# All engines' orders anew, w_in sent ahead of x of pair 2, and waits put in another order or taken once

### What does this kernel compute?

```python
def _layer_norm(x, gamma, beta, eps=1e-05):
    mean = jnp.mean(x, axis=(-2, -1), keepdims=True)
    var = jnp.mean(jnp.square(x - mean), axis=(-2, -1), keepdims=True)
    return (x - mean) * jax.lax.rsqrt(var + eps) * gamma + beta

h = _noise_encoding(t, E)
h = jax.nn.silu(h @ W1 + b1)
h = h @ W2 + b2
scale = (h @ Wsc + bsc)[:, None, :]
shift = (h @ Wsh + bsh)[:, None, :]
out = jax.nn.silu(scale * _layer_norm(x, gamma, beta) + shift)
out = out @ W_in + b_in
out = jax.nn.silu(scale * _layer_norm(out, gamma, beta) + shift)
out = out @ W_out + b_out
return out + x
```

### Which lines change?

w_in is sent ahead of x of pair 2 on the DMA queue. The lists of calls of all engines, the tables that count them, the banks of the products and the columns of each stats(i) are in a new order. Waits for things that stay true (constants and weights loaded, paddings set) are taken once in an engine's list and no longer in each function, and in functions with several waits their order is changed. The squares get 32 buffers where they had 4, and the wait for an old one is gone. Branches of the program that its tables did not use are deleted. The operations, their shapes and their counts stay as they are. The diff, cut to the start of each list and to examples of the waits:

```diff
-PRODUCTS = (('Y', 0, 1, 0, 2, 0), ('Y', 0, 0, 0, 2, 1), ('Y', 1, 0, 0, 2, 3), ('Y', 1, 1, 0, 2, 2), ('Y', 2, 1, 0, 2,
-    4), ('Y', 2, 0, 0, 2, 0), ('O', 0, 1, 0, 2, 1), ('O', 0, 0, 0, 2, 3), ('Y', 3, 0, 0, 2, 2), ('Y', 3, 1, 0, 2, 3),
...
+PRODUCTS = (('Y', 0, 0, 0, 2, 0), ('Y', 0, 1, 0, 2, 1), ('Y', 1, 0, 0, 2, 2), ('Y', 1, 1, 0, 2, 3), ('Y', 2, 1, 0, 2,
+    4), ('Y', 2, 0, 0, 2, 1), ('O', 0, 0, 0, 2, 0), ('O', 0, 1, 0, 2, 2), ('Y', 3, 1, 0, 2, 3), ('Y', 3, 0, 0, 2, 0),
...
-STATS = ((('mean1', 0),), (('var1', 0),), (('mean1', 1),), (('var1', 1),), (('mean1', 2),), (('var1', 2),), (('mean2',
-    0), ('mean1', 3)), (('mean2', 1),), (('vars', 0), ('var1', 3)), (('mean1', 4),), (('vars', 1), ('mean2', 2),
-    ('var1', 4)), (('vars', 2), ('mean2', 3), ('mean1', 5)), (('vars', 3), ('var1', 5), ('mean2', 4)), (('vars', 4),
-    ('mean2', 5)), (('vars', 5), ('mean2', 6)), (('vars', 6), ('mean2', 7)), (('vars', 7),))
...
+STATS = ((('mean1', 0),), (('var1', 0),), (('mean1', 1),), (('var1', 1),), (('mean1', 2),), (('mean2', 0), ('var1',
+    2)), (('mean1', 3),), (('var1', 3),), (('vars', 0), ('mean2', 1)), (('mean1', 4), ('vars', 1)), (('var1', 4),
+    ('mean2', 2)), (('vars', 2), ('mean2', 3), ('mean1', 5)), (('var1', 5), ('vars', 3), ('mean2', 4)), (('vars', 4),
+    ('mean2', 5)), (('vars', 5), ('mean2', 6)), (('mean2', 7), ('vars', 6)), (('vars', 7),))
...
-N_SQUARES = 4
+N_SQUARES = 4 * NP
...
             sp.dma_start(beta_sb[:], beta).then_inc(beta_in, 16)
-            sp.dma_start(x_sb[:, 2], x[2]).then_inc(x_in[2, 0], 16)
             sp.dma_start(win_sb[:], w_in).then_inc(win_in, 16)
-            sp.dma_start(x_sb[:, 3], x[3]).then_inc(x_in[3, 0], 16)
-            sp.dma_start(x_sb[:, 4], x[4]).then_inc(x_in[4, 0], 16)
+            sp.dma_start(x_sb[:, 2], x[2]).then_inc(x_in[2], 16)
+            sp.dma_start(x_sb[:, 3], x[3]).then_inc(x_in[3], 16)
...
             power(0)
             centre1(0, 1)
+            pool.wait_ge(gamma_in, 16)
             weigh_gamma(0, 1)
+            power(1)
+            pool.wait_ge(beta_in, 16)
             weigh_beta(0, 1)
-            power(1)
             centre1(1, 1)
             weigh_gamma(1, 1)
             weigh_beta(1, 1)
...
             def square2(p, c, b):
                 i = SQUARES.index((p, c, b))
-                act.wait_ge(eps_set, 1)
                 act.wait_ge(shift2_ready, count(SHIFTED, p))
                 act.wait_ge(y_mm, count(Y_DONE, (p, c)))
-                if i >= N_SQUARES:
-                    act.wait_ge(squared, i - N_SQUARES + 1)
...
             copy_beta()
+            act.wait_ge(cond_ready, 1)
             activate1(0, 0, 0)
             activate1(0, 0, 1)
+            activate1(0, 1, 1)
             activate1(0, 1, 0)
-            activate1(0, 1, 1)
             sum_w_in(0)
+            sum_w_in(1)
             activate1(1, 0, 0)
-            sum_w_in(1)
             activate1(1, 0, 1)
             activate1(1, 1, 0)
             activate1(1, 1, 1)
+            act.wait_ge(eps_set, 1)
+            square2(0, 1, 1)
             square2(0, 1, 0)
             square2(0, 0, 0)
-            square2(0, 1, 1)
             square2(0, 0, 1)
-            square2(1, 0, 1)
             activate1(2, 0, 0)
             activate1(2, 1, 0)
+            activate1(2, 0, 1)
             activate1(2, 1, 1)
-            activate1(2, 0, 1)
...
             def add_b2():
+                dve.wait_ge(h2_mm, 1)
                 dve.wait_ge(pads_set, 2)
-                dve.wait_ge(const_in, 16)
-                dve.wait_ge(h2_mm, 1)
...
             def normalise2(p, b):
-                dve.wait_ge(beta_ps_ready, 1)
                 await_rstd(dve, "2", p)
...
             add_b_cond()
+            weigh_beta(1, 0, 0, 2)
+            bn_stats1(2, 0)
             bn_stats1(2, 1)
-            bn_stats1(2, 0)
+            aggregate1(2, 0)
+            bn_stats1(3, 0)
             aggregate1(2, 1)
-            aggregate1(2, 0)
-            weigh_beta(1, 0, 0, 2)
+            bn_stats1(3, 1)
+            deviation(2)
+            dve.wait_ge(wsum_ready, C)
+            weigh_rowsum0(0)
+            spread1(2, 0)
+            spread1(2, 1)
+            weigh_rowsum1(0)
             negate_mean(2)
-            deviation(2)
+            bn_stats1(4, 1)
+            stats1_variance(2)
+            dve.wait_ge(b_in_c_ready, 1)
+            mean_shift2(0)
+            aggregate1(3, 1)
+            aggregate1(3, 0)
             weigh_gamma(2, 0, 0, 2)
-            spread1(2, 1)
-            spread1(2, 0)
-            bn_stats1(3, 1)
-            bn_stats1(3, 0)
-            weigh_rowsum0(0)
-            aggregate1(3, 0)
-            aggregate1(3, 1)
-            weigh_rowsum1(0)
-            stats1_variance(2)
-            bn_stats1(4, 1)
-            mean_shift2(0)
             deviation(3)
-            bn_stats1(4, 0)
+            bn_stats1(5, 1)
             weigh_rowsum0(1)
-            aggregate1(4, 1)
+            spread1(3, 1)
             spread1(3, 0)
             weigh_rowsum1(1)
             negate_mean(3)
-            spread1(3, 1)
-            bn_stats1(5, 1)
+            weigh_beta(2, 0, 0, 2)
+            stats1_variance(3)
+            weight2(0, 1, 1)
+            dve.wait_ge(beta_ps_ready, 1)
+            add_beta(2, 1)
+            weight2(0, 1, 0)
+            variance2(0)
             mean_shift2(1)
-            weigh_beta(2, 0, 0, 2)
-            variance2(0)
-            add_beta(2, 1)
-            stats1_variance(3)
-            weight2(0, 1, 0)
-            weight2(0, 1, 1)
             bn_stats1(5, 0)
+            aggregate1(4, 1)
+            weight2(0, 0, 1)
+            weight2(0, 0, 0)
+            aggregate1(5, 1)
+            normalise2(0, 1)
+            normalise2(0, 0)
+            bn_stats1(4, 0)
+            weight2(1, 0, 1)
+            aggregate1(5, 0)
+            weight2(1, 0, 0)
             aggregate1(4, 0)
-            weight2(0, 0, 0)
-            aggregate1(5, 0)
...
             def layer1(p, c, k):
 
+                pe.wait_ge(act1_ready, count(ACT1, *[(p, b, k) for b in range(BP)]))
                 if k == 0:
                     bank_free(("Y", p, c, 0, BP))
-                if ("Y", p, c, 0, BP) == PRODUCTS[0][:5] and k == 0:
-                    pe.wait_ge(win_in, 16)
-                pe.wait_ge(act1_ready, count(ACT1, *[(p, b, k) for b in range(BP)]))
...
             def layer2(p, c, k):
 
+                pe.wait_ge(act2_ready, count(ACT2, *[(p, b, k) for b in range(BP)]))
                 if k == 0:
                     bank_free(("O", p, c, 0, BP))
-                if k == 0:
-                    pe.wait_ge(wout_in, 16)
-                pe.wait_ge(act2_ready, count(ACT2, *[(p, b, k) for b in range(BP)]))
...
             warm(5)
             stats(2)
             cond_rows_begin()
+            stats(3)
             cond_rows_end()
-            stats(3)
             conditioning()
             warm(4)
+            pe.wait_ge(win_in, 16)
+            layer1_half(0, 0, 0, 0)
             layer1_half(0, 1, 0, 0)
-            layer1_half(0, 0, 0, 0)
-            stats(4)
             layer1_half(0, 1, 0, 1)
             layer1_half(0, 0, 0, 1)
             layer1_half(0, 1, 1, 0)
+            stats(4)
+            layer1_half(0, 0, 1, 0)
             layer1_half(0, 1, 1, 1)
-            layer1_half(0, 0, 1, 0)
             stats(5)
             layer1_half(0, 0, 1, 1)
             stats(6)
             layer1(1, 0, 0)
+            layer1(1, 1, 0)
+            stats(7)
+            layer1(1, 1, 1)
+            stats(8)
             layer1(1, 0, 1)
-            stats(7)
-            stats(8)
-            layer1(1, 1, 0)
-            layer1(1, 1, 1)
             layer1(2, 1, 0)
             layer1(2, 0, 0)
+            layer1(2, 1, 1)
+            layer1(2, 0, 1)
+            pe.wait_ge(wout_in, 16)
+            layer2(0, 0, 0)
             stats(9)
-            layer1(2, 0, 1)
-            layer1(2, 1, 1)
+            layer2(0, 1, 0)
+            layer2(0, 0, 1)
+            layer2(0, 1, 1)
+            layer1(3, 1, 0)
             stats(10)
-            layer2(0, 1, 0)
-            layer2(0, 1, 1)
-            layer2(0, 0, 0)
-            layer2(0, 0, 1)
             layer1(3, 0, 0)
```

More of the change, by code:

```diff
@@ L98 @@
 LEASED = ACCUMULATORS - 1
-SUMMED_BY_DVE = tuple(p for p in range(NP) if p not in SUMMED_BY_ACT)
 STAT_OF = {column: i for i, columns in enumerate(STATS) for column in columns}
@@ L194, in build @@
         gamma_in, beta_in = sem("gamma_in"), sem("beta_in")
-        x_in = {(p, b): sem(f"x_in{p}_{b}") for p in range(NP) for b in (range(BP) if p in BY_BATCH else (0,))}
+        x_in = [sem(f"x_in{p}") for p in range(NP)]
         out_done = sem("out_done")
@@ L276, in await_rstd @@
             engine.wait_ge(rstd_ready, 1 + POWER_OF[layer, GROUP_OF[p] if layer == "1" else p])
-        def await_x(engine, p, b=None):
-            for i in range(BP) if p in BY_BATCH and b is None else (b,) if p in BY_BATCH else (0,):
```

(229 more changed lines are left out.)

262 lines of the change are left out of this document (104 added, 158 removed), and 10 rows, old and new, of the table PRODUCTS.

### Where does the old version spend its time?

One profiled execution on the slowest core, in us unless ns is written; L12 is line 12 of the kernel. 1 busy time (PEld: TensorE's weight loads), 2 busy tenths in 40 slices (PEclk: granted clock), 3 DMA queues, 4 the chain that ended last, 5 costly groups with the idle time before them and its releaser, 6 DMA issues.

```text
span 78.1 us, 1304 instructions
## 1 busy us (share of the span) xinstructions
PE 71.6 (92%) x281; PEld 36.9 (47%) x281; DVE 63.6 (81%) x188; ACT 56.6 (72%) x177; POOL 44.0 (56%) x54
## 2 busy tenths in 40 slices
PE   4999788898979999999999999999999999999950
PEld 1367546486453544435345444435453445654320
DVE  1095699999999999999998989993899999319560
ACT  4211603798999999999999999999999998700000
POOL 6000078996879999999997999999030120000000
PEclk9999999999999999999999999999999999999997
DMA  1699999999900000033030030070000035602844
GB/s 19 247 436 399 429 396 403 415 402 410 350 27 4 0 0 0 0 134 131 3 138 0 0 134 8 0 262 15 0 0 0 0 134 193 252 25 106 297 162 174
DMA packets 5047, 11.92 MB, mean 153 GB/s; under 512 B 688, under 2 KB 1200, under 8 KB 4912
## 3 DMA queue, kind: packets, MB, share of 16 engines
q1 hardware_dynamic: 4896, 11.33, 37.8%
q10 hardware_dynamic: 144, 0.52, 1.7%
HBM read 7.65 MB, written 4.19 MB: 152 GB/s over the span
## 4 chain that ended last, share of the span: by engine, by line
PE 77%; DVE 10%; issue 5%; ACT 4%; ACTq 0%; DVEq 0%
PE acc L1067 31%; PE acc L1043 29%; PE acc L966 6%; PE acc L1078 4%; DVE bn L644 4%; PE stat L1019 3%; ACT act L461 2%; PE acc L972 1%; DVE act L724 1%; PE acc L1087 1%; ACT h L417 1%; PE beta_ps L1094 1%; DVE stat_in L651 1%; DVE o_sb L777 1%; DVE acc L711 1%
## 5 line engine op out<-in xcount | busy, mean ns | idle before, releaser
L461 ACT ACTIVATE act<-act,cond 128x256 f32<-128x256 f32 x64 | 35.6, 598 | 1.4 <-DVE cond L637 0.5
L1043 PE MATMUL acc<-act,win_sb 128*128 128x512 f32 x56 | 26.2, 602 | 0.0
L1067 PE MATMUL acc<-act,wout_sb 128*128 128x512 f32 x56 | 25.7, 598 | 0.0
L332 POOL TENSOR_TENSOR rstd<-variance,minus_half 128x2 f32<-128x2 f32 (+1 forms) x14 | 10.4, 750 | 16.8 <-DVE variance L696 9.1
L347 POOL TENSOR_TENSOR act<-act,gamma_sb 128x512 f32<-128x512 f32 x13 | 16.4, 1283 | 0.6
L777 DVE SCALAR_TENSOR_TENSOR o_sb<-acc,const_sb,x_sb 128x512 f32<-128x512 f32 (+1 forms) x18 | 12.0, 684 | 4.5 <-PE acc L1067 4.1
L1067 PEld LDWEIGHTS acc<-act,wout_sb 128*128 128x128 f32 x56 | 10.3, 190 | 10.7 <-issue 7.2
L1043 PEld LDWEIGHTS acc<-act,win_sb 128*128 128x128 f32 x56 | 10.0, 190 | 10.8 <-issue 7.6
L485 ACT ACTIVATE squares<-acc,shift 128x256 bf16<-128x256 f32 x32 | 14.7, 467 | 0.1
L765 DVE SCALAR_TENSOR_TENSOR act<-acc,shift,gamma_sb 128x256 f32<-128x256 f32 x32 | 14.4, 475 | 0.0
L772 DVE SCALAR_TENSOR_TENSOR act<-act,rstd,beta_ps 128x512 f32<-128x512 f32 x16 | 11.8, 741 | 0.0
(11 more groups left out here) (67 smaller groups left out, 53.9 us busy)
## 6 DMA issues: line engine op xcount, KB each, us to landing
x_sb<-x_dram SPq DMA_DIRECT2D x7, 512.0 KB, 11.2
out_dram<-o_sb SPq DMA_DIRECT2D x14, 256.0 KB, 2.0
w_sb<-w_dram SPq DMA_DIRECT2D x1, 1024.0 KB, 6.2
wss_sb<-wss_dram SPq DMA_DIRECT2D x1, 768.0 KB, 8.5
x_sb<-x_dram ACTq DMA_DIRECT2D x1, 512.0 KB, 3.9
out_dram<-o_sb SPq DMA_DIRECT2D x4, 128.0 KB, 2.0
w_sb<-w_dram SPq DMA_DIRECT2D x1, 256.0 KB, 4.2
gamma_sb<-gamma_dram SPq DMA_DIRECT2D x1, 256.0 KB, 6.4
```

The costliest lines, as they stand in the source:

```text
L332: nc.gpsimd.tensor_tensor(rstd[:, i, 0:k], variance[:, i, 0:k], minus_half[:, 0:k], ALU.pow).then_inc(rstd_ready, 1)
L461: return nc.scalar.activation(buf[:, c, b], buf[:, c, b], ACT.Silu, bias=cond[:, 1, c, i:i + 1], scale=cond[:, 0, c, i:i + 1], **kw)
L1043: mm = nc.tensor.matmul(y_slot(p, c)[:].rearrange("p b s -> p (b s)"), win_sb[:, k, c * P:(c + 1) * P], act1[:, p, k].rearrange("p b s -> ...
L1067: mm = nc.tensor.matmul(bank_of(("O", p, c, 0, BP))[:].rearrange("p b s -> p (b s)"), wout_sb[:, k, c * P:(c + 1) * P], act2[:, p, k].rear ...
```

### How fast was the old version?

| what | value |
|---|---|
| device time, median of 3 runs | 79.95 us (79.87 to 79.97) |
| span of the profiled execution (its own device time is not listed) | 78.1 us |
| TensorE matmul (PE) busy | 71.6 us, 92%, 281 instructions |
| TensorE weight load (PEld) busy | 36.9 us, 47% |
| VectorE (DVE) busy | 63.6 us, 81%, 188 instructions |
| ScalarE (ACT) busy | 56.6 us, 72%, 177 instructions |
| GpSimd (POOL) busy | 44.0 us, 56%, 54 instructions |
| DMA | 11.92 MB, mean 153 GB/s |

### What was predicted before the run?

TensorE was taken to set the time from 22.54 us on, VectorE nearly as full, so gains lay only ahead of that. Filled wait (at most 0.53 us), pair 2 0.2 us earlier, w_in 0.1 us: sum -0.3 us, 79.65 us, range 78.8 to 80.6.

### Did it help?

The edit cost 0.78% of the run time.

| | before | after |
|---|---|---|
| device time, median | 79.98 us (79.83 to 80.58, 22 runs) | 80.55 us (80.21 to 81.33, 22 runs) |
| ratio to before | 1 | 1.0078, 95% interval 1.0053 to 1.0104 |
| profiled execution: device time / span | not listed / 78.1 us | 81.20 us / 79.4 us |

The runs of the changed kernel fall into two groups with nothing between: 12 runs from 80.21 to 80.75 us (spans near 78.5 us) and 10 from 81.09 to 81.33 us (spans near 79.4 us). The profiled one belongs to the second. Before, there is one spread. With 12 runs in one group and 10 in the other, the median falls into the gap, halfway between 80.35 and 80.75 us; the groups' own medians are 80.30 and 81.21 us.

The account below looks back on a forecast made before the run.

Parts of the forecast that it names:

- TensorE's wait for the squares would be filled by products of pair 1: Ahead of 22.54 us: three of pair 1's four products, moved ahead of a statistic, fill TensorE's idle time; at most 0.53 us.
- The first product of pair 1 would wait for the statistics of pair 3: Counted against the gain: these statistics are queued on VectorE behind more work; no size of its own given.
- Pair 2 would start 0.2 us earlier: VectorE reaches pair 2's last beta addition behind one x statistic less (681 ns), one weighting more (475 ns): only 0.2 us earlier.
- w_in first would give 0.1 us: w_in ahead of x of pair 2 ends a weight-load wait; ScalarE's first activations come nearly then, so 0.1 us.
- Shorter handoffs would be hidden where an engine is full: On full engines, shorter handoffs were to stay hidden; no gain counted.
- The strongest way to the other side: In TensorE's gapless block, two handoffs each one VectorE operation late: costs 1.2 us against 0.3 us, 80.8 us; slower overall 0.35.

### Why was the prediction wrong?

The forecast was 0.3 us faster, 79.65 us; the kernel became 0.57 us slower, 80.55 us against 79.98 us.

The main cause is the new order of the calls. With the same new waits, the old lists take 79.52 us and the new ones 80.55 us, 1.03 us more. That has two parts. With all statistics of pairs 3 to 7 reading data that had long landed, the new lists took 80.11 us: so 0.44 us of the median are late landings, and 0.59 us are the lists themselves. With the statistics of pair 3 alone reading other data it took 80.39 us, so 0.16 us of the 0.44 us are x of pair 3 and 0.28 us the landings behind it. Against this the new waits, with the 32 buffers for the squares, gained 0.45 us; measured alone in the old order they gave 79.52 us against 79.97 us. The three terms, -0.45, +0.44 and +0.59 us, come to +0.58 us. Taken as ratios to the kernel before in the same rounds they are -0.46, +0.57 and +0.52 us, and by the intervals each is known to 0.2 to 0.3 us. The landing term also hangs on how the runs fell: the group whose profiled run has x of pair 3 late has its median at 81.21 us, the other at 80.30 us, and that 80.55 us came out between them is the mix of 10 and 12 runs. That this lies just inside the stated range, up to 80.6 us, is luck.

Of the lists' share, one part shows in every trace: from the first product of pair 2 to the end of TensorE's work it is 50.54 to 50.62 us in the three kernels with the old lists and 50.87 to 51.01 us in the seven with the new ones.

Step by step:

- **TensorE's wait for the squares would be filled by products of pair 1, worth up to 0.53 us.** Right as a mechanism: that wait is gone and the profile shows no idle time of TensorE from the first product of pair 1 to the last one. But it brought nothing, because of the next step.
- **The first product of pair 1 would wait for the statistics of pair 3.** This was seen and given no size, and here the sum failed. The product began at 21.52 us instead of 19.93 us. The new order wants x of pair 3 on VectorE right behind the statistics of pair 2; VectorE was there at 16.4 us, x of pair 3 was whole at 17.77 us, and VectorE stood still for 1.42 us. The old order did not ask for it before 17.6 to 17.7 us. The prediction looked at VectorE's queue only and never at when each x lands. With the statistics of pair 3 alone reading other data, the group of runs near 81.2 us disappeared. The next landing is close as well: where nothing on VectorE waits for x of pairs 3 to 7, it begins the first statistic of pair 4 at 18.59 to 18.74 us, while x of pair 4 is whole at 18.90 to 19.02 us in the same traces. That this makes up the 0.28 us was not tried on its own. When x of pair 3 lands (16.2 to 16.7 us or 17.6 to 17.8 us) goes with the time at which a 16 KB fetch of instructions begins, at or before 15.56 us where it is late and from 15.79 us on where it is not; that the fetch delays it is likely from ten profiles, and was not tried.
- **Pair 2 would start 0.2 us earlier, with one statistic less and one weighting more on VectorE.** Its first product started at 25.59 us instead of 24.58 us: 1.0 us later, in a run of the slower group. With no wait for x of pairs 3 to 7 it started at 24.61 us, near the old start, and still behind the 24.27 us of the old lists with the new waits. Putting the addition of beta back ahead of the weighting, in that kernel, went with a start at 24.37 us and gained no time (80.23 against 80.11 us).
- **w_in first would give 0.1 us.** It gave nothing that shows. The first half product still waited for ScalarE and began at 15.32 us, before at 15.18 us. In the new lists, sending x of pair 2 first again left both groups of runs where they were (80.26 to 80.69 and 81.05 to 81.15 us). In the old lists the move alone cost 0.57 us (80.54 against 79.97 us), since the statistics of pair 2 there began the moment x of pair 2 landed, 14.3 us, and slipped to 15.0 us. The new lists had put another operation in that place on VectorE, until 15.02 us.
- **Shorter handoffs would be hidden where an engine is full.** Wrong by 0.45 us: the waits and the 32 buffers alone brought the statistic that opens the block without gaps from 22.54 to 22.25 us. From the statistics of pair 2 to those of pair 3, VectorE ran the same calls in 3.28 us instead of 3.37 us, with no idle time booked in either trace. A row without idle time between operations does not show that an engine's pace is free of its waits.
- **The strongest way to the other side, two handoffs in the full block late by 0.48 to 0.68 us each.** This came true in kind, smaller: weight loads that stand still for 0.5 us or more ahead of a product went from three (the old lists with the new waits) to ten (the new lists with no wait for x of pairs 3 to 7), and the three worst stretches of matmuls lost 0.21 to 0.26 us each. In these two traces the stretch from the first product of pair 2 on is 0.40 us longer with the new lists, where the rival had priced 1.2 us; it was counted as the exception.

What stays open is most of what makes those handoffs late. One is found in the traces: near 36.4 us in the run with no wait for x of pairs 3 to 7, a product waits for its PSUM bank until VectorE has done the second weighting of pair 2 for one half (36.36 us), and the new list puts an addition of beta for pair 4 (0.75 us) between the two weightings. No run moved that call. The one repair that was tried, at the start of pair 2, brought no time.

### What carries over to other kernels?

Where an order of calls is changed against streaming loads, put the landing time of each load beside the time at which the new order first asks for it, with the worst case of the landing: an order that asks at 16.4 us for what lands at 16.3 us in one run and at 17.8 us in another stands still for 1.4 us in the second. Change waits and order in separate steps, since one gained 0.45 us here while the other lost 1.03 us. On a TensorE that shows no idle time, compare how long equal runs of matmuls take (1.72 us for four) and how long weight loads stand still, since stalls of 0.2 us appeared there only. Then look up what each of them was released by: of the three worst, all booked to an activation, one had waited for a PSUM bank.

### What did the runs show of the hardware?

Unexpected was that one transfer of 512 KB can land whole at 16.2 us or lack one of its sixteen parts until 17.8 us, in kernels with the same bytes ahead of it on the queue, and that the lag goes on to later transfers (with the early part of the order put back, x of pair 3 was on time at 16.27 us, and VectorE then waited 0.74 us for x of pair 5, until 20.83 us). Taking standing waits once, changing the order of others and giving the squares 32 buffers took 116 semaphore waits out of the trace and 0.45 us out of a kernel whose VectorE looked full.
